# Graph network kernel: the extra columns of the attention scores as one float32 product of 11 rows, and ScalarE as issuer of the weighted-pair stores

### What is the reference?

```python
h = jnp.maximum(_layernorm(x), 0.0);  x = x + L0(h)        # GCN: normalised sum over edges
h = jnp.maximum(_layernorm(x), 0.0)                         # layer 1: attention
q_all = h @ Wq.T + bq; k_all = h @ Wk.T + bk; v_all = h @ Wv.T + bv
e = edge_attr @ We.T                                        # edge_attr: 10 columns
alpha = (q_all[dst] * (k_all[src] + e)).sum(-1) * scale
ex = exp(alpha - segment_max(alpha, dst)[dst])
agg = segment_sum((v_all[src] + e) * ex / denom[dst], dst)
x = x + batchnorm(relu(agg + h @ Wskip.T + bskip))
h = jnp.maximum(_layernorm(x), 0.0)                         # layer 2: weighted sum
x = x + segment_sum(edge_weight * h[src], dst) @ W.T + b
h = jnp.maximum(_layernorm(x), 0.0)
x = x + segment_sum(h[src] @ W3, dst) + h @ Wself           # layer 3
```

### What does the change do?

Attributes and the extras of the queries stay float32 instead of being split into three bfloat16 parts: the extra product has 11 rows, its operands are loaded without being repeated three times, and the splitting ahead of the attention (two subtractions of VectorE and one copy of ScalarE for each block of attributes, three VectorE operations for each block of queries) goes away. The store of each chunk of weighted pairs built beside the attention is issued by ScalarE, in the step after its last copy, instead of by SyncE.

```diff
-    XP = 3 * X1
-    XX = 3 * XP
-    ea_x = dram("attr_parts", [GQ, XP, GR, P], bf16)
+    ea_x = dram("turned_attrs", [GQ, X1, GR, P], f32)
-    x_d = dram("window_query_extras", [3, X1, NP], bf16)
+    x_d = dram("window_query_extras", [X1, NP], f32)
...
-        GX = r1[0:XX, at:at + AR * GR * P // 2].bitcast(bf16).rearrange("p (u m) -> p u m", u=AR)
-        at += AR * GR * P // 2
+        GX = r1[0:X1, at:at + AR * GR * P].rearrange("p (u m) -> p u m", u=AR)
+        at += AR * GR * P
-        extras = [l2[0:XX, j * P // 2:(j + 1) * P // 2].bitcast(bf16) for j in range(AR)]
+        extras = [l2[0:X1, j * P:(j + 1) * P] for j in range(AR)]
... SyncE, load_queries(k)
-                extra = x_d.rearrange("i a (w n) -> (i a) w n", n=P)[:, bass.ds(number, 1), :].broadcast_to([XP, 3, P])
+                extra = x_d.rearrange("a (w n) -> a w n", n=P)[:, bass.ds(number, 1), :].rearrange("a w n -> a (w n)")
                 sp.dma_start(extras[k % AR], extra).then_inc(s_qw[k % AR], 16)
-                parts = ea_x[k].rearrange("r j e -> r (j e)").unsqueeze(0).broadcast_to([3, XP, GR * P])
-                sp.dma_start(GX[:, k % AR, :], parts).then_inc(s_qw[k % AR], 16)
+                sp.dma_start(GX[:, k % AR, :], ea_x[k].rearrange("r j e -> r (j e)")).then_inc(s_qw[k % AR], 16)
... SyncE, the loop of the attention
-                if k % 2 == 1 and (k - 11) // 2 in range(PRE_CH):
-                    store_pairs((k - 11) // 2)
... VectorE, ahead of the attention
-            def attr_rest(k):
-                v.wait_ge(s_ahm, 2 * k + 1)
-                tt(ea_rem, rows_ea[:, k % 2, :].rearrange("p (e a) -> p a e", a=ED), ea_parts[:, 0, 1:X1, :], ALU.subtract).then_inc(s_arl, 1)
-            def attr_low(k):
-                v.wait_ge(s_ahm, 2 * k + 2)
-                tt(ea_parts[:, 2, 1:X1, :], ea_rem, ea_parts[:, 1, 1:X1, :], ALU.subtract).then_inc(s_arl, 1)
...
-                v.scalar_tensor_tensor(rest, psum[0:X1, 6 + b % 2, 0:n * P], xbias[:, 0:1], QX3[:, 0, at],
-                                       ALU.add, ALU.subtract).then_inc(s_qx, 1)
-                v.wait_ge(s_qx, 2 * b + 1)
-                step(v.tensor_copy(QX3[:, 1, at], rest))
-                tt(QX3[:, 2, at], rest, QX3[:, 1, at], ALU.subtract).then_inc(s_qx, 1)
... ScalarE
-                activation(ea_parts[:, 0, 1:X1, :], rows_ea[:, k % 2, :].rearrange("p (e a) -> p a e", a=ED), ACT.Copy).then_inc(s_ahm, 1)
-            def attr_middle(k):
-                act.wait_ge(s_arl, 2 * k + 1)
-                activation(ea_parts[:, 1, 1:X1, :], ea_rem, ACT.Copy).then_inc(s_ahm, 1)
+                activation(ea_turn[:, 1:X1, :], rows_ea[:, k % 2, :].rearrange("p (e a) -> p a e", a=ED), ACT.Copy).then_inc(s_atn, 1)
...
+            def store_pairs_beside(c):
+                act.wait_ge(s_we, 4 * c + 4)
+                act.dma_start(bw_d[c // 4][:, HB * (c % 4):HB * (c % 4 + 1)],
+                              staged[c % 3].rearrange("m (q c) -> m q c", c=P)).then_inc(s_bst[c % 3], 16)
             for k in range(STEPS):
                 if k - 3 in range(GN):
                     ...
                     activation(ET, bank4(5), ACT.Copy).then_inc(s_etc, 1)
+                if k % 2 == 1 and (k - 5) // 2 in range(PRE_CH):
+                    store_pairs_beside((k - 5) // 2)
```

More of the change, by code:

```diff
@@ L180, in gnn_kernel @@
         at = 2 * P * ED
[L181 to L185, removed]
+        ea_flat = hflat[:, at:at + X1 * P]
+        ea_turn = ea_flat.rearrange("p (a e) -> p a e", a=X1)
+        assert at + X1 * P <= NH
         rows_srcf = pairs(R2[:, 4 * P:4 * P + PC])
@@ L267, in gnn_kernel @@
         QK = QT.rearrange("p (w n) -> p w n", n=P)
-        QX3 = r1b[0:X1, 0:3 * NP].rearrange("p (i m) -> p i m", i=3)
-        q_rem = l2[0:X1, 0:2 * 4 * P].rearrange("p (u m) -> p u m", u=2)
+        QX = r1[0:X1, 0:NP]
         at = 0
@@ L395, in gnn_kernel @@
         s_eaw = [sem("attr_rows_stored0"), sem("attr_rows_stored1")]
-        s_ahm = sem("attr_high_and_middle_parts_written")
-        s_arl = sem("attr_rests_and_low_parts_written")
-        s_axw = sem("attr_parts_stored")
+        s_atn = sem("attrs_turned_in_their_rows")
+        s_axw = sem("turned_attrs_stored")
         s_loc = sem("pair_rows_are_numbers")
@@ L430, in gnn_kernel @@
         s_qh = sem("turned_queries_and_extras_copied")
-        s_qx = sem("turned_queries_extras_parted")
         s_qd = sem("queries_stored")
@@ L584, in _ @@
                     k = b // 4 - 2
-                    sp.wait_ge(s_arl, 2 * k + 2)
+                    sp.wait_ge(s_atn, k + 1)
                     for j in range(GR):
@@ L639, in _ @@
                 sp.dma_start(q_d[:, w0_:w0_ + n, :], QK[:, w0_:w0_ + n, :]).then_inc(s_qd, 16)
-                sp.wait_ge(s_qx, 2 * b + 2)
-                sp.dma_start(x_d[:, :, w0_ * P:(w0_ + n) * P].rearrange("i a m -> a i m"), QX3[:, :, w0_ * P:(w0_ + n) * P]).then_inc(s_qd, 16)
+                sp.dma_start(x_d[:, w0_ * P:(w0_ + n) * P], QX[:, w0_ * P:(w0_ + n) * P]).then_inc(s_qd, 16)
             sp.wait_ge(s_att, 1)
@@ L658, in store_pairs @@
                 sp.wait_ge(s_we, 4 * c + 4)
-                o = (staged if c < PRE_CH else staged2)[c % 3]
+                o = staged2[c % 3]
                 sp.dma_start(bw_d[c // 4][:, HB * (c % 4):HB * (c % 4 + 1)],
@@ L802, in gather_attrs @@
                     pool.wait_ge(s_eaw[k % 2], 16 * (k // 2))
-                    pool.wait_ge(s_arl, 2 * k - 3)
+                    pool.wait_ge(s_atn, k - 1)
                 tile = bass.IndirectOffsetOnAxis(ap=toff[:, k:k + 1], axis=0)
@@ L1129, in _ @@
             v.wait_ge(s_hinit, 48)
-            step(v.memset(ea_parts[:, 0, 0, :], 1.0))
-            step(v.memset(ea_parts[:, 1:3, 0, :], 0.0))
+            step(v.memset(ea_turn[:, 0, :], 1.0))
             v.sem_inc(s_hsplit, 1)
-            def attr_rest(k):
-                v.wait_ge(s_ahm, 2 * k + 1)
-                tt(ea_rem, rows_ea[:, k % 2, :].rearrange("p (e a) -> p a e", a=ED), ea_parts[:, 0, 1:X1, :], ALU.subtract).then_inc(s_arl, 1)
-            def attr_low(k):
-                v.wait_ge(s_ahm, 2 * k + 2)
-                tt(ea_parts[:, 2, 1:X1, :], ea_rem, ea_parts[:, 1, 1:X1, :], ALU.subtract).then_inc(s_arl, 1)
             def weight_parts(g):
@@ L1155, in _ @@
                         weight_parts(b // 4 - 2)
[L1156 to L1159, removed]
                     q = 4 * b + i
@@ L1566, in _ @@
                 if b >= 2:
-                    t.wait_ge(s_qx, 2 * b - 3)
                     t.wait_ge(s_qh, 2 * b - 2)
@@ L1570, in _ @@
                 mm(psum[0:X1, 6 + b % 2, 0:n * P], C[:, F:FX], HT[:, w0_ * P:(w0_ + n) * P]).then_inc(s_q, 1)
-            t.wait_ge(s_qx, 2 * NB)
             t.wait_ge(s_qh, 2 * NB)
@@ L1781, in _ @@
                         attr_high(b // 4 - 1)
-                    if u == 7 and b % 4 == 0 and 2 <= b // 4 < 2 + PB:
-                        attr_middle(b // 4 - 2)
                     if b < NBK:
@@ L1829, in _ @@
                 act.wait_ge(s_q, b + 1)
-                activation(QX3[:, 0, w0_ * P:(w0_ + n) * P], psum[0:X1, 6 + b % 2, 0:n * P], ACT.Identity,
+                activation(QX[:, w0_ * P:(w0_ + n) * P], psum[0:X1, 6 + b % 2, 0:n * P], ACT.Identity,
                            bias=xbias[:, 0:1]).then_inc(s_qh, 1)
```

### Where does the old version spend its time?

One profiled execution on the slowest core, in us unless ns is written; L12 is line 12 of the kernel. 1 busy time (PEld: TensorE's weight loads), 2 busy tenths in 40 slices (PEclk: granted clock), 3 DMA queues, 4 the chain that ended last, 5 costly groups with the idle time before them and its releaser, 6 DMA issues.

```text
span 5838.8 us, 102733 instructions
## 1 busy us (share of the span) xinstructions
PE 4903.8 (84%) x38297; PEld 3532.1 (60%) x38297; DVE 3809.3 (65%) x6119; ACT 2151.3 (37%) x3962; POOL 2084.4 (36%) x2152
## 2 busy tenths in 40 slices
PE   1399999858888888888888888859999998869997
PEld 0276666537777777777777777735555543546665
DVE  4888888566666666666666666638999986430001
ACT  0266666535454544454554445431222210000001
POOL 5122200027666666666666666600000000001110
PEclk6699999979999999999999999979999999789998
DMA  7256665437777777777777677748999999346664
GB/s 210 71 194 211 208 199 192 138 123 197 194 193 196 194 196 194 195 193 196 192 197 192 187 198 193 194 119 254 287 294 292 291 283 258 91 159 206 203 203 123
DMA packets 1256468, 1154.88 MB, mean 198 GB/s; under 512 B 468015, under 2 KB 1149860, under 8 KB 1207060
## 3 DMA queue, kind: packets, MB, share of 16 engines
q1 hardware_dynamic: 1155080, 982.40, 56.9%
q0 software_dynamic: 87488, 151.98, 10.8%
q10 hardware_dynamic: 13407, 13.91, 0.9%
HBM read 691.89 MB, written 468.81 MB: 199 GB/s over the span
## 4 chain that ended last, share of the span: by engine, by line
PE 49%; SPq 24%; DVE 9%; DMA 9%; issue 6%; ACT 2%; POOL 1%; DVEq 0%; ACTq 0%; POOLq 0%
PE psum L1387 47%; DMA weighted_blocks<-HT 5%; SPq L624 4%; DVE R L860 4%; SPq L613 3%; SPq L483 3%; SPq L627 3%; DMA H<-local_dst_pairs 3%; SPq L621 2%; SPq L505 2%; SPq L632 2%; DVE H L860 1%; ACT HT L1705 1%; DVE ACC L860 1%; ACT R L1705 1%
## 5 line engine op out<-in xcount | busy, mean ns | idle before, releaser
L1705 ACT ACTIVATE HT<-psum 98x512 f32<-98x512 f32 (+2 forms) x1527 | 987.6, 688 | 1000.2 <-DMA weighted_blocks<-HT 612.3
L1387 PE MATMUL psum<-R,HT 128*128 128x384 bf16 x6076 | 1084.6, 326 | 59.8 <-DVEq L1376 59.8
L1387 PE MATMUL psum<-R 128*128 128x98 bf16 (+3 forms) x6858 | 991.3, 283 | 70.2 <-DVE R L860 27.8
L837 POOL DMA_INDIRECT G<-gather_table,cols_pc x908 | 867.5, 955 | 506.3 <-issue 251.3
L837 POOL DMA_INDIRECT H<-gather_table,cols_pc x896 | 854.7, 954 | 437.7 <-issue 244.4
L1387 PE MATMUL psum<-R,ACC 128*98 128x128 bf16 x10752 | 806.4, 225 | 60.0 <-ACT HT L1705 56.9
L1705 ACT ACTIVATE H<-psum 128x512 f32<-128x512 f32 (+1 forms) x752 | 448.8, 600 | 1053.4 <-PE psum L1387 601.6
L1387 PEld LDWEIGHTS psum<-R,ACC 128*98 128x98 bf16 x10752 | 757.7, 129 | 88.0 <-ACT HT L1705 83.2
L1387 PEld LDWEIGHTS psum<-R,HT 128*128 128x128 bf16 x6076 | 566.9, 97 | 383.7 <-DVEq L1376 60.1
L1387 PEld LDWEIGHTS psum<-R 128*128 128x128 bf16 (+1 forms) x6858 | 574.6, 112 | 227.2 <-issue 36.8
L860 DVE TENSOR_TENSOR HT<-HT,psum 128x512 f32<-128x512 f32 (+1 forms) x949 | 608.1, 654 | 150.0 <-PE psum L1387 146.7
(11 more groups left out here) (237 smaller groups left out, 6018.8 us busy)
## 6 DMA issues: line engine op xcount, KB each, us to landing
weighted_blocks<-HT SPq DMA_DIRECT2D x224, 784.0 KB
adjacency_blocks<-HT SPq DMA_DIRECT2D x74, 1568.0 KB, 5.7
ACC<-weighted_blocks SPq DMA_DIRECT2D x74, 1568.0 KB, 12.8
R<-weighted_blocks SPq DMA_DIRECT2D x74, 1568.0 KB, 11.8
HT<-adjacency_blocks SPq DMA_DIRECT2D x50, 1568.0 KB, 6.5
H<-local_dst_pairs SPq DMA_DIRECT2D x113, 512.0 KB
weighted_blocks<-H SPq DMA_DIRECT2D x72, 784.0 KB
R<-attr_parts SPq DMA_DIRECT2D x451, 99.0 KB
```

The costliest lines, as they stand in the source:

```text
L837: pool.indirect_dma_start(out=slot(p)[:, 0:F], out_offset=None, in_=table, in_offset=edge).then_inc(s_g[p // GR % 8], 16)
L1387: return nc.tensor.matmul(o, lhs_t, rhs, start=start, stop=stop)
L1705: return nc.scalar.activation(o, a, f, **kw)
```

### How fast was the old version?

| | before |
|---|---|
| time, median of 3 (lowest to highest) | 5834.36 us (5828.4 to 5836.33) |
| profiled execution: its time, its span | 5840.43 us, 5838.8 us |
| PE / PEld busy | 4903.8 us (84%) / 3532.1 us (60%) |
| DVE / ACT / POOL busy | 3809.3 (65%) / 2151.3 (37%) / 2084.4 us (36%) |
| mean granted TensorE clock | 0.924 of full |
| 2200 to 3400 us, all within the attention: PE / DVE / ACT / POOL busy | 1010.99 / 821.33 / 595.88 / 808.17 us |
| the same stretch: granted clock, DMA share, DMA rate | 0.94, 0.72, 194 GB/s |

### What was predicted before the run?

The prediction took stalls behind SyncE's late queue to hold attention steps at 5.66 us, falling to 5.2: 451 x (5.66 - 5.2) = 207 us, plus 15 us ahead, so 5834 - 222 = 5612 us. It predicted 5610 us, 5525 to 5735.

### Did it help?

Faster: a run takes 2.2% less time than it did.

| | before | after |
|---|---|---|
| time, median | 5830.81 us (8 runs) | 5702.18 us (8 runs, 5696.91 to 5707.04) |
| ratio | | 0.9781, 95% interval 0.9769 to 0.9793 |
| span of the profiled execution | 5838.8 us | 5696.2 us |
| mask of the first and of the last score row begins at | 1279.8 and 3809.6 us | 1255.8 and 3667.5 us |
| the attention, per step (450 intervals) | 5.622 us | 5.359 us |

The change is 2.2% faster; the forecast was 3.8%. Of the 142.6 us between the two spans, 118.1 lie in the attention and 24.0 ahead of it; what follows the attention is as long as before.

A forecast was written before the change was run, and what follows sets the result against it.

The forecast's parts named there:

- the SyncE queue made stores and local rows late: Attention: SyncE's late issues cause ScalarE's 298 us wait for stores and VectorE's 218 us for local rows; the change ends both.
- the float32 product adds 0.64 us a step on TensorE: Extra product in attention: 1.02 us more less some 0.16 of tail, against 0.22 now, raising TensorE's 4.35 us to 4.99.
- 0.2 us of stalls would stay above two floors near 5.0 us: Attention step: floors of 4.99 us on TensorE and 4.96 on GpSimd, plus 0.2 for remaining stalls, make 5.2 us.
- work ahead of the attention saves 15 us: Ahead of the attention: VectorE no longer makes parts of queries and attributes, saving 15 us, a guess from no row.
- The sum: Whole kernel: 451 x (5.66 - 5.2) = 207 us saved, and 15 us more: 5834 - 222 = 5612 us.
- stalls might have another cause and stay, 5965 us: Attention: stalls stay, TensorE pays 0.64 us, half hidden: 451 x 0.32 = 144 us more; chance of slower 0.10.

### Why was the prediction right in its direction and too large in its gain?

**Main cause of the outcome.** The change trades stalls for TensorE work. Before, the attention took 5.62 us a step: TensorE's own 4.35 and stalls. After, it takes 5.36 us, all of it TensorE at the full granted clock (busy 1200.00 us of 1,200, where it was 1010.99 at 0.94). The float32 product of 11 rows lengthened TensorE's step by 1.02 us, from 4.35 to 5.37, and TensorE became what bounds the step. With the same 11 rows in bfloat16 (which leaves the lower parts out of the scores), all else as changed, a step took 5.00 us, where GpSimd's gathers bound it, and the kernel 5544 us instead of 5702. So about half of the gain that the end of the stalls had to give went into the product: with the shorter loads alone, measured beside the same kernel before (5876 us), the kernel took 5706 us with the product in float32 and 5540 in bfloat16.

**That the SyncE queue made stores and local rows late: right.** In 1,200 us ScalarE had waited 298 us for stores and VectorE 218 us for local rows; after, neither waits for a DMA. SyncE's queue itself waited 39 us for other engines before, and 377 us after, nearly all of it for sums to be ready. With the store alone moved to ScalarE the waits for local rows stayed at 210 us, SyncE's queue waited only 3 us and held 26% of the chain, and the kernel took 5642 us. With the shorter issues alone, the store left on SyncE, both waits went (5706 us). So the shorter loads are enough to end both, and the move of the store, which ends only one of them by itself, is worth nothing beside the shorter loads: 5702 with it, 5706 without, and 5544 and 5540 us where the product is bfloat16. A shortage of DMA bandwidth is no rival: with the store alone moved the DMAs carried 209 GB/s and with the shorter loads and the product in bfloat16 198, without a wait for a store, against 194 before.

**That the float32 product adds 0.64 us a step on TensorE: the failed step.** This term of the sum was too small: it measured 1.02. The data type costs 0.68 (on 128 rows 5.03 us a step in float32, 4.35 in bfloat16), near what was forecast. Of the missing 0.38, 0.34 comes of having 11 rows: padded with zeros to 128 rows the same float32 product gave 5.03 instead of 5.37 us a step and 5555 instead of 5702 us. The forecast took the price from the neighbour product in the trace, which has 128 rows, and no row of the kernel before showed a product as low as 11 between products of full height in this loop.

The Trainium skill, "TensorEngine Tiling (Array Packing)", Key Properties, says that changing the tiling mode drains TensorE. By that rule, a product of few rows between full ones would stall at both ends if it ran in a mode of its own, and the trace agrees as far as it goes: the groups just before, at and after the 11 rows are each longer by 0.10 to 0.14 us, and at 128 rows none is. That the 11-row product ran in another mode was not seen itself.

**That 0.2 us of stalls would stay above two floors near 5.0 us: wrong the other way.** The forecast added them because TensorE and GpSimd came out nearly level. Nothing was left: 5.359 us on the average of 450 steps beside 5.37 for one of them. In the kernel padded to 128 rows, where TensorE needs 5.03 us and GpSimd's four gathers about 5.0, the average is 5.029 too.

**That work ahead of the attention saves 15 us: small and in the right direction.** The attention began 24.0 us earlier (1279.8 to 1255.8 us), and with the store alone moved it began at 1279.5, so this comes of the parts that are no longer made.

**The sum.** The forecast had 5.2 us a step. It came to 5.36: 0.38 more for TensorE's product, 0.2 less for stalls, and 0.02 less of roundings; 0.16 x 451 = 72 us. The kernel before averaged 5.62 and not the 5.66 of the stretch that was read, another 17 us of gain that was not there to have; 9 us came back ahead of the attention. 72 + 17 - 9 = 80 of the 90 us between 5612 and 5702. The other 10 come of reading steps from profiled executions, which lie 142.6 us apart, while the medians lie 128.6 apart. Two errors of opposite sign hid each other in part, so that the measured time lies within the stated range is partly luck. With the stalls alone forecast rightly, at 5.0 us a step, it would have been about 5520 us; with the product rightly sized and the 0.2 kept, the forecast would have been 4.35 + 1.02 + 0.2 = 5.57 us a step and a gain of some 55 us, less than half of the measured one.

**That stalls might have another cause and stay, 5965 us: did not happen.** They all went.

What isn't settled: why the kernel before took 5831, 5876 and 5840 us in three comparisons, of which the last two ran on different chips. SyncE's instructions before can be read in the trace (medians): the extras 0.92 and the attributes 0.73 us in each step, a load of attributes by edge 1.8 us every second step, a load of window numbers 2.0 us every fourth. The change cut the first two to 0.37 and 0.33 us, so 0.95 us a step was relief enough, with the longest of its instructions left.

### What carries over to other kernels?

When a queue of issues holds up a pipeline, add up what it issues in a step, and ask which part of a change relieves it and which part is paid for: here shorter loads gave the whole relief, and the float32 product that came with them took back 158 us, so that the other half of the change alone was the faster kernel (5642 us against 5702). Price a matmul by a neighbour of the same height (rows contracted) as well as the same data type and width, and by the distance between starts, not by its duration. A product of few rows between products of full height is worth trying padded with zeros.

### What did the runs show of the hardware that was not expected?

- A product of 11 rows x 512 columns between products of 128 rows cost TensorE 0.34 us more than one of 128 rows in float32 (5.37 against 5.03 us a step) and 0.29 us more in bfloat16 (4.64 against 4.35), at the full granted clock in each of these steps. The number of rows bought nothing and cost time.
- A weight load overlapped a running product of full height (2525.78, inside the product from 2525.30 to 2526.21) and did not overlap one of 11 rows (2535.03, the product from 2533.99 to 2535.04). The Trainium skill, "TensorE: Matmul & The Clock Gate", The mechanism, states in its list that a weight load overlaps a matmul in flight only when their row groups differ; its paragraph ahead of the list also lets a load go ahead into a background weight buffer. Here loads and matmuls of all 128 rows did overlap, so the list as worded doesn't hold, and the measurement decides.
- The granted clock of TensorE, a mean of its two levels (1.2 and 2.4 GHz), was 0.94 of the higher over 1,200 us in which it was busy 1010.99 us and stood still up to 5 us at a time, and 1.00 over 1,200 us in which it never stood still. The stalls cost a little clock besides their own length.
- SyncE held its queue 0.92 us (median of 451) for an issue to 99 rows of 256 bytes, read three times over from 33, and 0.73 us for one to 99 rows of 1 KB, against 0.37 and 0.33 us for the same two issues to 11 rows of 512 bytes and 2 KB. Neither the number of rows nor the repeating explains it alone: the queries, to 128 rows of 512 bytes, held the queue 0.34 us, and the local rows, one source row repeated on 128, 0.42 us. What in the 99-row loads was long was not tested.
